# A scan with paired high and low halves, and its work regrouped over the engines, in a fused MoE, LSTM and leaky-scan kernel

**Profiler page.** One profiled execution on the slowest core, in us unless ns is written; L12 is line 12 of the kernel. 1 busy time (PEld: TensorE's weight loads), 2 busy tenths in 40 slices (PEclk: granted clock), 3 DMA queues, 4 the chain that ended last, 5 costly groups with the idle time before them and its releaser, 6 DMA issues.

```text
span 1269.4 us, 81517 instructions
## 1 busy us (share of the span) xinstructions
PE 1217.5 (96%) x33812; PEld 1165.7 (92%) x33812; DVE 1135.6 (89%) x6833; ACT 702.2 (55%) x3780; POOL 382.7 (30%) x1300
## 2 busy tenths in 40 slices
PE   4899999999999999999999999999999999999984
PEld 4689999999999999999999999999999999999873
DVE  6889999999999999999999999999999999999863
ACT  4555555555555555555555555555555555555543
POOL 3112333333223333223333323233332233332222
PEclk8999999999999999999999999999999999999855
DMA  9000000000000000000000000000000000000000
GB/s 301 7 8 11 12 9 11 12 13 12 11 12 9 11 13 12 13 11 8 13 10 13 12 11 13 9 12 10 13 13 11 13 9 12 6 9 9 6 7 8
DMA packets 34627, 22.62 MB, mean 18 GB/s; under 512 B 19280, under 2 KB 33232, under 8 KB 34256
## 3 DMA queue, kind: packets, MB, share of 16 engines
q1 hardware_dynamic: 33024, 17.31, 4.7%
q10 hardware_dynamic: 1232, 0.10, 0.1%
HBM read 13.20 MB, written 4.19 MB: 14 GB/s over the span
## 4 chain that ended last, share of the span: by engine, by line
PE 91%; DVE 5%; issue 2%; ACT 1%; POOL 1%; DMA 1%; ACTq 0%; POOLq 0%; DVEq 0%
PE fo_ps L787 20%; PE up_ps L787 20%; PE ig_ps L787 20%; PE tok_ps L787 17%; PE scan_ps L787 14%; DVE gate_sums L714 1%; DVE moe_sum L611 1%; DMA router_bias<-router_b_dram 1%; PE tok_ps L868 0%; DVE gated L741 0%; DVE s_pre L748 0%; DVE parts L731 0%; ACT cell_gates L472 0%; DVE h_both L756 0%; DVE hid_lo L636 0%
## 5 line engine op out<-in xcount | busy, mean ns | idle before, releaser
L416 POOL TENSOR_TENSOR s_lo<-s_hist,s_hi 128x16 f16<-128x16 f32 x511 | 128.8, 252 | 791.8 <-ACT s_hist L489 791.7
L472 ACT ACTIVATE cell_gates<-gate_sums 128x48 f32<-128x48 f32 x512 | 125.1, 244 | 307.0 <-DVE gate_sums L714 306.9
L787 PE MATMUL fo_ps<-h_both,Wh_lo 128*128 128x8 f16 x4096 | 251.6, 167 | 15.1 <-DVE h_both L756 12.7
L787 PE MATMUL fo_ps<-h_both,Wh_hi 128*128 128x16 f16 x4096 | 250.5, 169 | 0.0
L714 DVE TENSOR_REDUCE gate_sums<-fo_ps 128x16 f32<-128x32 f32 x1024 | 190.4, 186 | 56.7 <-PE fo_ps L787 49.3
L787 PEld LDWEIGHTS fo_ps<-h_both,Wh_lo 128*128 128x128 f16 x4096 | 192.1, 96 | 44.7 <-DVE h_both L756 19.5
L787 PE MATMUL up_ps<-x_hi,W1e_hi 128*128 128x128 f16 x1024 | 194.2, 220 | 2.1 <-DVE hid_hi L625 1.7
L787 PE MATMUL up_ps<-x_hi,W1e_lo 128*128 128x128 f16 x1024 | 193.9, 220 | 0.0
L787 PE MATMUL up_ps<-x_lo,W1e_hi 128*128 128x128 f16 x1024 | 193.9, 220 | 0.0
L481 ACT ACTIVATE cell_gates<-gate_sums 128x16 f32<-128x16 f32 x512 | 111.3, 217 | 148.5 <-DVE gate_sums L714 148.5
L787 PE MATMUL ig_ps<-h_both,Wh_hi 128*128 128x16 f16 x4096 | 176.5, 169 | 0.0
(11 more groups left out here) (164 smaller groups left out, 4613.7 us busy)
## 6 DMA issues: line engine op xcount, KB each, us to landing
x_in<-x_dram SPq DMA_DIRECT2D x32, 128.0 KB, 2.5
out_dram<-y SPq DMA_DIRECT2D x64, 64.0 KB, 1.9
W1e_sb<-W1e_dram SPq DMA_DIRECT2D x4, 512.0 KB, 9.0
W2e_sb<-W2e_dram SPq DMA_DIRECT2D x4, 512.0 KB, 8.8
w_sb<-w_dram SPq DMA_DIRECT2D x3, 512.0 KB, 8.4
Wx_sb<-Wx_dram SPq DMA_DIRECT2D x1, 1024.0 KB, 10.0
Wh_sb<-Wh_dram SPq DMA_DIRECT2D x1, 1024.0 KB, 11.1
gateW<-L_W_dram SPq DMA_DIRECT2D x2, 256.0 KB, 3.3
```

Source lines behind the costliest of these rows:

```text
L416: pool.tensor_tensor(s_lo[:, (scan + 1) % 2], was, s_hi[:, (scan + 1) % 2], ALU.subtract)\
L472: act.activation(now[:, 0:3 * HB], gate_sums[:, s % 2, 0:3 * HB], ACT.Tanh, scale=0.5 / SCALE)\
L787: return mm(to, w, a, start=start, stop=True, skip_group_check=True)
```

**Old kernel.**

- time, median of 3 runs: 1267.96 us (1267.9 to 1268.83)
- profiled execution, its own time: 1271.16 us
- its span: 1269.4 us
- PE busy: 1217.5 us (96%)
- PE weight load busy: 1165.7 us (92%)
- VectorE (DVE) busy: 1135.6 us (89%)
- ScalarE (ACT) busy: 702.2 us (55%)
- GpSimd (POOL) busy: 382.7 us (30%)
- granted TensorE clock, mean: 0.968
- chain that ended last: PE 91%, DVE 5%, issue 2%

**Computes.**

```python
x = x + _L0_cond_ref(x, cond, ...)     # x1 = x * (2 + gate(cond))
x = x + _L1_cond_ref(x, cond, ...)     # shared GLU unit, 8 experts with gelu, top 2 of 8 by a router

# L2, LSTM, over t, starting from h = cond, c = 0:
A = xw_t + h @ Wh
i, f, o, g = sigmoid(A[:, :D]), sigmoid(A[:, D:2*D]), sigmoid(A[:, 2*D:3*D]), tanh(A[:, 3*D:])
c = f * c + i * g
h = o * tanh(c)
x = x + hs

# L3, leaky scan over t, with z = x, starting from s = cond:
gate = sigmoid(s @ Ws.T + z_t @ Wz.T + b)
s = tanh(s * (1 - alpha) + gate * z_t)
x = x + ss
```

**Modification.** The scan's state lies as high and low half side by side (`s_both`), so the high weights meet both in one matmul of 16 columns, into two PSUM planes that VectorE then adds up (`s_sums`); the low weights meet the high half as before: 8 matmuls per step where there were 12. The low-weight matmuls stay behind the i and g tiles; the paired ones go behind the o tiles, with the first fill piece of the step ahead of the o tiles. VectorE's two scan operations (gate times z, plus leak) become the reduction and one `tensor_tensor_scan` over pairs, placed between h and its low half; GpSimd makes the sum of z and leak ahead. ScalarE makes the next state at the head of the next step, between the two gelus, and the high half of z, which VectorE made before. The scan's inputs move from the end of a step to the middle of the next. GpSimd's wide operations wait for the low half of h of their step. x1 is made four steps earlier, and fill pieces are moved, some in halves.

```diff
-    0: [("up", 0, 0), ("up", 0, 1), ("up", 0, 2), ("up", 0, 3)],
-    2: [("up", 1, 0), ("up", 1, 1)],
-    3: [("up", 1, 2), ("up", 1, 3), ("up", 2, 0)],
-    4: [("up", 2, 1), ("down", 0, 0)],
+    -1: [("up", 0, 0, 0)],
+    0: [("up", 0, 0, 1), ("up", 0, 1), ("up", 0, 2), ("up", 0, 3)],
+    1: [("up", 1, 0)],
+    2: [("up", 1, 1)],
+    3: [("up", 1, 2), ("up", 1, 3), ("up", 2, 0), ("up", 2, 1, 0)],
+    4: [("up", 2, 1, 1), ("down", 0, 0)],
...
-    9: [("up", 5, 0), ("up", 5, 1)],
-    10: [("down", 4, 0), ("down", 4, 1), ("up", 6, 0)],
+    9: [("up", 5, 0), ("up", 5, 1), ("down", 4, 0)],
+    10: [("down", 4, 1), ("up", 6, 0)],
...
-    20: [("gate", 0, 0), ("gate", 0, 1), ("gate", 0, 2)],
-    21: [("gate", 0, 3), ("gate", 0, 4), ("gate", 0, 5)],
-    22: [("gate", 0, 6), ("gate", 0, 7)],
+    20: [("gate", 0, 0), ("gate", 0, 1), ("gate", 0, 2), ("gate", 0, 3)],
+    21: [("gate", 0, 4), ("gate", 0, 5), ("gate", 0, 6)],
+    22: [("gate", 0, 7)],
...
-X1_AT, X1_SPLIT_AT, LOGITS_AT, POW_AT, ROUTING_AT = -15, -14, -13, -10, -9
+X1_AT, X1_SPLIT_AT, LOGITS_AT, POW_AT, ROUTING_AT = -19, -15, -13, -10, -9
-Z_AFTER, SCAN_INPUTS_AFTER, Y_AFTER = PART, PART + 2, LAG + PART + 3
+Z_AFTER, SCAN_INPUTS_AFTER, Y_AFTER = PART, LAG, LAG + PART + 3
...
# GpSimd
+            def behind_h(s):
+                if 0 <= s < T - 1:
+                    pool.wait_ge(lo_ready, s + 2)
+
+            def add_leaked(scan):
+                add = s_add[:, scan // PART % 2, scan % PART].rearrange("p b k n -> p k b n")
+                pool.wait_ge(z_ready, scan // PART + 1)
+                pool.wait_ge(leaked_ready, scan + 1)
+                pool.tensor_tensor(add[:, :, :, 1], add[:, :, :, 0], leaked[:, :, :], ALU.add).then_inc(add_ready, 1)
...
+                        behind_h(s)
                         pool.tensor_tensor(x1_p[1][:, c % 2], x1T[:, c % 3], x1_p[0][:, c % 2], ALU.subtract)\
...
-                    pool.tensor_tensor(s_lo[:, (scan + 1) % 2], was, s_hi[:, (scan + 1) % 2], ALU.subtract)\
+                    pool.tensor_tensor(s_both[:, (scan + 1) % 2, :, 1, :], was, s_both[:, (scan + 1) % 2, :, 0, :], ALU.subtract)\
                         .then_inc(s_lo_ready, 1)
                     pool.tensor_tensor(leaked[:, :, :], was, leak[:, :, :], ALU.mult).then_inc(leaked_ready, 1)
+                    add_leaked(scan + 1)
...
# ScalarE
+            def next_state(scan):
+                if not 0 <= scan < T:
+                    return
+                act.wait_ge(s_pre_done, scan + 1)
+                if scan < T - 1:
+                    act.activation(s_both[:, (scan + 1) % 2, :, 0, :], s_pre, ACT.Tanh, scale=0.5).then_inc(s_hi_ready, 1)
+                act.activation(s_hist[:, scan // PART % 2, :, scan % PART, :], s_pre, ACT.Tanh, scale=0.5)\
+                   .then_inc(s_hist_ready, 1)
+
             for s in range(BEGIN, END + 1):
+                scan = s - LAG
+                gelu(s, 0)
+                next_state(scan - 1)
                 split_high(s)
-                scan = s - LAG
+                gelu(s, 1)
+                p = part_at(s, Z_AFTER)
+                if p is not None:
+                    wait(act, scan_in_done, p)
+                    act.wait_ge(z_ready, p + 1)
+                    act.activation(z_p[0][:, :, :], z_of[p % 2], ACT.Copy).then_inc(z_high, 1)
...
-                if 0 <= scan < T:
-                    act.wait_ge(s_done, scan + 1)
-                    act.activation(s_gate[:, :, :],
-                                   scan_ps[:, :, scan % PART * B:(scan % PART + 1) * B], ACT.Tanh,
-                                   scale=0.5 / SCALE).then_inc(s_sig, 1)
...
                 if 0 <= scan < T:
-                    act.wait_ge(s_pre_done, scan + 1)
-                    if scan < T - 1:
-                        act.activation(s_hi[:, (scan + 1) % 2], s_pre[:, :, :], ACT.Tanh).then_inc(s_hi_ready, 1)
-                    act.activation(s_hist[:, scan // PART % 2, :, scan % PART, :], s_pre[:, :, :], ACT.Tanh)\
-                       .then_inc(s_hist_ready, 1)
+                    act.wait_ge(s_summed, scan + 1)
+                    act.activation(s_turn[:, :, :, 1].rearrange("p b k -> p k b"),
+                                   s_sums[:, :].rearrange("p (k b) -> p k b", b=B), ACT.Tanh, scale=0.5 / SCALE).then_inc(s_sig, 1)
...
# VectorE
                 if 0 <= scan < T:
-                    dve.wait_ge(s_sig, scan + 1)
-                    dve.scalar_tensor_tensor(out=gated[:, :, :], in0=s_gate[:, :, :], scalar=1.0,
-                                             in1=z[:, scan // PART % 2, :, scan % PART, :], op0=ALU.add,
-                                             op1=ALU.mult).then_inc(s_gated, 1)
+                    s_at = scan % PART * B
+                    dve.wait_ge(s_done, scan + 1)
+                    dve.tensor_reduce(s_sums[:, :].rearrange("p (o b) -> p o b", b=B),
+                                      scan_ps[:, :, :, s_at:s_at + B].rearrange("p a o b -> p o b a"), AX.X, ALU.add)\
+                       .then_inc(s_summed, 1)
                 route_step(s)
-                if 0 <= scan < T:
-                    dve.wait_ge(s_gated, scan + 1)
-                    dve.wait_ge(leaked_ready, scan + 1)
-                    dve.scalar_tensor_tensor(out=s_pre[:, :, :], in0=gated[:, :, :], scalar=0.5,
-                                             in1=leaked[:, :, :], op0=ALU.mult, op1=ALU.add).then_inc(s_pre_done, 1)
...
                     dve.scalar_tensor_tensor(out=h_now, in0=o, scalar=1.0, in1=tc, op0=ALU.add, op1=ALU.mult)\
                        .then_inc(h2_ready, 1)
-                    if s < T - 1:
-                        dve.wait_ge(h2_ready, s + 1)
-                        dve.tensor_tensor(h_both[:, (s + 1) % 2, :, 1, :], h_now, h_both[:, (s + 1) % 2, :, 0, :],
-                                          ALU.subtract).then_inc(lo_ready, 1)
+                if 0 <= scan < T:
+                    dve.wait_ge(s_sig, scan + 1)
+                    dve.wait_ge(add_ready, scan + 1)
+                    dve.tensor_tensor_scan(out=s_links[:, :, :, :].rearrange("p b k n -> p (b k n)"),
+                                           data0=s_turn[:, :, :, :].rearrange("p b k n -> p (b k n)"),
+                                           data1=s_add[:, scan // PART % 2, scan % PART].rearrange("p b k n -> p (b k n)"),
+                                           initial=0.0, op0=ALU.mult, op1=ALU.add).then_inc(s_pre_done, 1)
+                if 0 <= s < T - 1:
+                    dve.wait_ge(h2_ready, s + 1)
+                    dve.tensor_tensor(h_both[:, (s + 1) % 2, :, 1, :], h_now, h_both[:, (s + 1) % 2, :, 0, :],
+                                      ALU.subtract).then_inc(lo_ready, 1)
...
# TensorE
+                p = part_at(s, SCAN_INPUTS_AFTER)
+                if p is not None:
+                    scan_inputs(p)
                 if 0 <= scan < T:
                     s_at = scan % PART * B
                     pe.wait_ge(s_hi_ready, scan + 1)
                     for o in range(KD):
                         for k in range(KD):
-                            for w in leak_p:
-                                add(scan_ps[:, o, s_at:s_at + B], w[:, k, P * o:P * (o + 1)], s_hi[:, scan % 2, k, :])
-                    pe.wait_ge(s_lo_ready, scan + 1)
-                    for o in range(KD):
-                        for k in range(KD):
-                            ins = add(scan_ps[:, o, s_at:s_at + B], leak_p[0][:, k, P * o:P * (o + 1)],
-                                      s_lo[:, scan % 2, k, :])
-                    ins.then_inc(s_done, 1)
+                            add(scan_ps[:, 0, o, s_at:s_at + B], leak_p[1][:, k, P * o:P * (o + 1)],
+                                s_both[:, scan % 2, k, 0, :])
+                pieces = fill_pieces(s)
                 if 0 <= s < T:
+                    if p is None:
+                        fill(pieces[:1])
+                        pieces = pieces[1:]
                     pe.wait_ge(f_summed, s + 1)
...
                     ins.then_inc(o_done, 1)
-                fill(s)
+                if 0 <= scan < T:
+                    pe.wait_ge(s_lo_ready, scan + 1)
+                    for o in range(KD):
+                        for k in range(KD):
+                            ins = add(scan_ps[:, :, o, s_at:s_at + B], leak_p[0][:, k, P * o:P * (o + 1)],
+                                      s_both[:, scan % 2, k])
+                    ins.then_inc(s_done, 1)
+                fill(pieces)
```

More of the change, by code:

```diff
@@ L83 @@
 HID_LO_LATE_AT = {2: 6, 3: 8, 4: 9, 5: 10, 6: 12, 7: 13, 8: 14, 9: 16}
-X1_AT, X1_SPLIT_AT, LOGITS_AT, POW_AT, ROUTING_AT = -15, -14, -13, -10, -9
+X1_AT, X1_SPLIT_AT, LOGITS_AT, POW_AT, ROUTING_AT = -19, -15, -13, -10, -9
 X2_AT, X2_LOW_AT = 19, (19, 20)
-Z_AFTER, SCAN_INPUTS_AFTER, Y_AFTER = PART, PART + 2, LAG + PART + 3
+Z_AFTER, SCAN_INPUTS_AFTER, Y_AFTER = PART, LAG, LAG + PART + 3
 BEGIN, END = base(0) + X1_AT, T - PART + Y_AFTER
```

(96 more changed lines are left out.)

**Outcome.** New time over old: 0.9972, so close to no change.

The changed kernel takes 1264.56 us (median of 10 runs, 1263.09 to 1266.59) against 1268.14 us of the kernel before on the same chip: a ratio of 0.9972, 95% interval 0.9962 to 0.9982. That is 3.6 us faster, clear of noise but small. The profiled execution took 1264.71 us, its span is 1262.9 us.

The account below looks back on a forecast made before the run. TensorE's issue was taken to bound heavy steps and the h chain light ones (2.25 us); of a cap of 0.08 us x 512 = 41 us, half, about 23 us, was kept, giving 1245 us, range 1216 to 1278.

Parts of the forecast that it names:

- The floor of 2.25 us stays: In steps with light TensorE fill, the unshortened h chain keeps the time between h writes at 2.25 us.
- The scan in front of the low half lifts the floor by perhaps 0.03 us: On VectorE between h and its low half, a scan of about 0.1 us uses up 0.07 us of slack.
- The rival that the scan waits for its tanh: Low half held 0.15 us every step, floor 2.40 us, kernel about 1304 us; chance of slower overall 0.21.
- The gain is capped near 41 us, and half of it is left: Over 512 steps, at most 0.08 us each can go; about 23 us, or 0.045 us a step, was forecast.
- all 0.10 us of the four matmuls: TensorE issue per step: four fewer scan matmuls at 24 ns each, 50 us over 512 if TensorE alone bound it.
- Moving fill in half pieces lets the heavy steps come near the floor: In TensorE's heavy steps, half pieces even the fill, so most come near 2.25 us; no separate size given.

**Why the prediction was right in direction and wrong in size.**

**The main cause.** The forecast took off one correction, a scan on VectorE that turned out to cost nothing, and left out what the new order puts on GpSimd and what it does at the start and the end. The changed kernel took 1264.6 us, 3.6 us less than 1268.1, where 23 us were forecast. Its first 488 steps became 12.2 us shorter (1135.2 to 1123.0 us), and some 8.6 us came back outside them: 1.7 us in the last 22 steps, 1.9 us behind the last h, and about 5.0 us ahead of the first h (an estimate, worked out below). Within the steps, the largest loss that a run isolated is one GpSimd operation: with the router's power made a subtraction, the changed kernel took 1257.0 us, 7.6 us less, 6.0 of them in the first 488 steps, while the same edit in the old kernel made no difference (1268.3 against 1269.7 us, interval of the ratio 0.9984 to 1.0003).

**What the four matmuls are worth.** With four scan matmuls per step left out of the old kernel, and the order kept, it took 1249.0 us, 19.1 us less, 16.8 of them in the first 488 steps (and 2.9 behind the last h, where the part left out shortens the scan). So the matmuls alone give less than the forecast, and in these steps the whole change is only 4.6 us behind them; without the power it is 1.4 us ahead (1117.0 against 1118.4 us). No run paired the halves in the old order, so what pairing gives by itself is not shown.

**How the power came onto the path.** In the old order ScalarE made the scan state at the end of a step, GpSimd its low half right behind, and the power (1.65 us) fell into a gap and ended 0.16 us before the next low half began. In the new order the state is made at the head of the next step, and GpSimd has an addition more per step. The power now runs from the end of one step's work into the next, the low half waits behind it in GpSimd's queue, and TensorE issues nothing for 0.30 us in one step of 16. The view of waits shows less of it than the starts do (0.16 us for the same gap), since a matmul's record of 0.17 us covers the rest.

**"The floor of 2.25 us stays": right.** The floor is the time of a step with little fill, set by the chain from one h to the next. Light steps measure 2.24 to 2.25 us before and after, and no kernel here, with eight or twelve matmuls, fell under it.

**"The scan in front of the low half lifts the floor by perhaps 0.03 us": wrong, but this cost nothing.** VectorE begins its small operations some 0.09 us apart, and where the scan stands there was a gap: h began at 603.71 us and its low half at 603.91. With the scan in it the low half begins 0.31 us behind the high half, 0.29 before. The rival that the scan waits for its tanh and holds the low half by 0.15 us did not come about: in a light step the tanh ends at 675.65 us and the scan begins at 675.75, right behind h.

**"The gain is capped near 41 us, and half of it is left": this is the step that failed.** The cap, 0.08 us a step down to the floor, was not passed. But "half" was not worked out from its terms: half of 41 is 20.5 us, the cap less the scan's 0.03 us a step would be about 26 us, and 23 us lies between. It rested on the one correction that did not occur, and left out those that did. The mean step fell by 0.026 us (2.325 to 2.300) where 0.045 was forecast. First, a step bound by TensorE does not give back all 0.10 us of the four matmuls: with these alone left out, the heaviest steps fell by 0.05 or 0.06 us. In the one looked at, the o tiles then begin 0.06 us behind the last scan matmul in place of 0.025, when VectorE's sum of the f tiles has ended. Second, the power costs 0.013 us a step (2.300 to 2.287 without it). Of what is left above the floor, the two steps of each period in which TensorE makes the scan's inputs measure 2.32 us. The start and the end of the kernel were not in the sum at all.

**"Moving fill in half pieces lets the heavy steps come near the floor": half right.** Old heavy places went (2.44 to 2.25, 2.50 to 2.32), new ones came. One, at 2.45, comes from the new wait of GpSimd's wide operations for the low half of h (the hold): it delays the low half of x2, and the first gate piece, which now stands ahead of the o tiles, waits for it by 0.20 us. Lifting this one hold brought nothing (1264.3 us), since GpSimd then slows VectorE instead.

**What the prediction did not price at all: the hold itself.** It gave VectorE's path no cost or gain from GpSimd. With every hold lifted the changed kernel took 1294.8 us, 2.05% more than the old one (interval 1.82 to 2.28%): VectorE's cell operation, which makes c on the path from gate to h, went from 175 to 254 ns in the mean between 600 and 800 us, and to 0.63 us at the most. In one place it took 0.53 us beside GpSimd's x1 operation and ended with it (726.34 and 726.31 us). The Trainium skill's page "SBUF — State Buffer", section "SBUF: two separate sides", says that a VectorE instruction with two SBUF inputs and a GpSimd instruction that reads SBUF lock each other out: the one that starts first has the shared ports for its whole length, and the other fully blocks. The trace agrees: the cell operation reads two SBUF operands and ends 0.03 us behind the GpSimd operation that began 0.21 us ahead of it. In the old kernel, which has no hold, the same operation took 174 to 176 ns throughout that stretch, so this collision comes with the new order. Without the hold the rest of the change does not pay.

**The ends, also not in the sum.** From 100 to 1180 us TensorE's granted clock is 1.00 of full speed in both kernels. It falls as the last expert matmuls run out (1199 us before, 1189 us after), and from 1240 to 1260 us it is 0.50, the 1.2 GHz level, in both. The last 22 steps, which lie mostly at this level, took 1.7 us more than before. After the last h only the scan is left, and its serial chain got longer, as the distance of two gate activations of ScalarE shows, 1.77 us after:

```profile
1248.49 0.23 ACT L527 ACTIVATE s_turn<-s_sums 128x16 f32<-128x16 f32 x1 [0.89 <-DVE s_sums L778]
...
1250.26 0.23 ACT L527 ACTIVATE s_turn<-s_sums 128x16 f32<-128x16 f32 x1 [0.89 <-DVE s_sums L778]
```

and 1.61 us before:

```profile
1252.56 0.18 ACT L476 ACTIVATE s_gate<-scan_ps 128x16 f32<-128x16 f32 x1 [0.66 <-PE scan_ps L787]
...
1254.17 0.18 ACT L476 ACTIVATE s_gate<-scan_ps 128x16 f32<-128x16 f32 x1 [0.66 <-PE scan_ps L787]
```

A reduction has come in between the matmuls and the activation. Some 11 scan steps lie there, 0.16 us each, which is most of the 1.9 us.

The start is the largest of the three. In the trace of the changed kernel the first h comes 2.1 us later, but the execution traced of the old kernel was a long one. Its trace and that of the old kernel with the subtraction agree to 0.1 us in the first 488 steps, the last 22 and the end (1135.2, 51.5 and 23.5 us), while the first h comes at 59.2 and at 55.2 us and the two executions took 1271.2 and 1267.2 us. So these two differ by their start. An estimate from this: an execution of the old kernel's median time would have its first h near 56.2 us, one of the changed kernel's near 61.2 us, 5.0 us later. With it the parts add up: 12.2 us less in the steps, and 1.7, 1.9 and 5.0 us more outside, leave 3.6 us.

**What stays open.** Over all traces the first h came at 59.3 to 62.2 us in the five with the changed order and at 55.2 to 59.2 in the three with the old one; what delays it was not taken apart by a run. Why the last 22 steps are slower was not isolated either. The longest three of them in the changed kernel (2.72, 2.94 and 2.72 us, where most others take 2.29 to 2.36) are those in which TensorE makes the scan's inputs, but no run put these back.

**What to carry to other kernels.**

When an operation is moved in one engine's order, price the whole queue it joins: look for the longest operation of every helper engine and ask whether the gap it hid in is still there, for a 1.65 us operation that was free became the largest loss of this change that a run isolated, 7.6 us. A cap that comes from a floor is only a cap; before a share of it is forecast, each step of the period should be laid out anew with its own waits, and the serial start and end counted apart. Where GpSimd works beside a VectorE chain of small two-input operations, its place in the step matters more than its length: holding it back was worth 30 us here, and the whole gain was an eighth of that.

**What was not expected of the hardware.**

A GpSimd power over 128x8 fp32 elements takes 1.65 us where a subtraction of the same shape takes 0.20 us. A scan over 128x32 on VectorE records 0.22 us, and the next operation begins 0.13 us after its start. So a chain of products and sums over pairs cost little more here than an elementwise operation of half its width (0.17 us, and 0.09 us to the next). A matmul of 16 columns begins as closely behind the last (0.025 us) as one of 8, so pairing two halves under one weight was free in issue here.
